# Expert weights and decays spread over the partitions by a DMA through DRAM in place of matmuls with the identity

## What was changed

For expert stages 1 to 7, the sync queue stores the two columns of weights to DRAM, waits for both stores to land, and loads them back with a broadcast over 128 partitions; stage 0 keeps its matmuls. For all eight recurrent stages the decays take the same way, and their matmuls with the float32 identity and VectorE's copies go. A store writes 512 separate elements, of 2 bytes for a weight and of 4 bytes for a decay.

```diff
@@ -65,8 +65,10 @@
     xnT_d = nc.dram_tensor("xnT", [NS, 128, KC * T], BF16, kind="Internal").ap()
     g_d = nc.dram_tensor("g_scr", [S, DM], F32, kind="Internal").ap()
 
+    w_d = nc.dram_tensor("w_scr", [NS, 2, 1, T], BF16, kind="Internal").ap()
+    a_d = nc.dram_tensor("a_scr", [NS, 1, T], F32, kind="Internal").ap()
+
     idb_d = nc.inline_tensor(np.eye(128, dtype=bfnp), name="c_idb").ap()
-    idf_d = nc.inline_tensor(np.eye(128, dtype=np.float32), name="c_idf").ap()
 
     row = np.arange(128) % 32
     cst = np.zeros((128, 8), np.float32)
...
@@ -228,6 +231,32 @@
                 def g_store(i):
                     e.wait_ge(sl_done, i + 1)
                     e.dma_start(out=g_d[i * 128:(i + 1) * 128, :], in_=gt[i % 2][:]).then_inc(g_out[i % 2], 16)
+
+                def w_store(s):
+
+                    e.wait_ge(gate_done, s + 1)
+                    with nc.allow_non_contiguous_dma("512 weights each"):
+                        for j, w in enumerate((w1c, w2c)):
+                            e.dma_start(out=w_d[s, j].rearrange("o (b p) -> (o p) b", p=128),
+                                        in_=w[:]).then_inc(w_out, 16)
+
+                def w_load(s):
+                    e.wait_ge(w_out, 32 * s)
+                    e.wait_ge(m1_done, NG * s)
+                    e.wait_ge(v_done, NG * s)
+                    e.dma_start(out=w1r[:], in_=w_d[s, 0].broadcast_to([128, T])).then_inc(w_in, 16)
+                    e.dma_start(out=w2r[:], in_=w_d[s, 1].broadcast_to([128, T])).then_inc(w_in, 16)
+
+                def a_spread(s):
+
+                    e.wait_ge(a_done, s + 1)
+                    with nc.allow_non_contiguous_dma("512 decays"):
+                        e.dma_start(out=a_d[s].rearrange("o (b p) -> (o p) b", p=128),
+                                    in_=acl[:]).then_inc(a_out, 16)
+                    e.wait_ge(a_out, 16 * (s + 1))
+                    if s >= 2:
+                        e.wait_ge(h_done, MC * (s - 1))
+                    e.dma_start(out=arep[s % 2][:], in_=a_d[s].broadcast_to([128, T])).then_inc(ar_in[s % 2], 16)
 
                 def end_load(i):
                     if i >= 2:
...
@@ -268,6 +296,12 @@
                         x_load(4 * (s + 2))
                         x_load(4 * (s + 2) + 1)
                     for p in range(1, 4):
+                        if p == 3:
+                            if s + 1 < NS:
+                                w_store(s + 1)
+                                w_load(s + 1)
+                            else:
+                                a_spread(0)
                         g_store(4 * s + p)
 
                 e.wait_ge(g_out[0], 16 * NB // 2)
@@ -278,6 +312,8 @@
                 end_load(1)
                 for i in range(NB):
                     s, p = divmod(i, 4)
+                    if p == 0 and s + 1 < NS:
+                        a_spread(s + 1)
                     e.wait_ge(o_done, i + 1)
                     e.dma_start(out=out_d[i * 128:(i + 1) * 128, :], in_=xl[i % 2][:]).then_inc(o_out[i % 2], 16)
                     if p == 0 and s + 2 < NS:
@@ -370,12 +406,13 @@
                     for b in range(4):
                         c = slice(b * 128, (b + 1) * 128)
                         for j in range(4):
-                            e.matmul(bank(b0)[32 * j:32 * j + 32, c], llm[:, b * 32:(b + 1) * 32],
+                            i = e.matmul(bank(b0)[32 * j:32 * j + 32, c], llm[:, b * 32:(b + 1) * 32],
                                      idb[:], start=True, stop=True, tile_position=(0, 32 * j))
-                        e.matmul(bank(b0 + 1)[:, c], w1c[:, b:b + 1].broadcast_to([128, 128]), idb[:],
-                                 start=True, stop=True)
-                        i = e.matmul(bank(b0 + 2)[:, c], w2c[:, b:b + 1].broadcast_to([128, 128]), idb[:],
+                        if s == 0:
+                            e.matmul(bank(b0 + 1)[:, c], w1c[:, b:b + 1].broadcast_to([128, 128]), idb[:],
                                      start=True, stop=True)
+                            i = e.matmul(bank(b0 + 2)[:, c], w2c[:, b:b + 1].broadcast_to([128, 128]), idb[:],
+                                         start=True, stop=True)
                     i.then_inc(pre_mm, 1)
 
                 def low_rank(g, w, first):
@@ -402,7 +439,7 @@
                 def wpro(s):
                     e.wait_ge(xn2_in[s % 2], 16 * (s // 2 + 1))
                     if s:
-                        e.wait_ge(arep_done, s)
+                        e.wait_ge(na4_done, s)
                     else:
                         e.wait_ge(fold_done, KC)
                         e.wait_ge(sl_done, 4 * (NS - 1) + 2)
@@ -419,14 +456,6 @@
                             i = e.matmul(bank(MISC)[:, b:b + 1], xnT[s % 2][:, c:c + 128], wdl[:, kc:kc + 1],
                                          start=(kc == 0), stop=(kc == KC - 1))
                     i.then_inc(dl_mm, 1)
-
-                def decay(s):
-                    e.wait_ge(na4_done, s + 1)
-                    e.wait_ge(a_done, s + 1)
-                    for b in range(4):
-                        i = e.matmul(bank(MISC)[:, b * 128:(b + 1) * 128],
-                                     acl[:, b:b + 1].broadcast_to([128, 128]), idf[:], start=True, stop=True)
-                    i.then_inc(ar_mm, 1)
 
 
                 e.wait_ge(idb_in, 16)
@@ -498,8 +527,6 @@
                                 wpro(0)
                             elif p == 2 and fc == 16:
                                 delta(0)
-                            elif p == 3 and fc == 8:
-                                decay(0)
                             for h in range(2):
                                 i = e.matmul(bank(b0 + h), hw[:, fc * T + p * 128:fc * T + (p + 1) * 128],
                                              WoT[:, fc * 1024 + h * 512:fc * 1024 + (h + 1) * 512],
...
@@ -568,8 +595,6 @@
                                              W_out[:, kc * 1024 + h * 512:kc * 1024 + (h + 1) * 512],
                                              start=(kc == 0), stop=(kc == MC - 1))
                         i.then_inc(out_mm, 1)
-                        if p == 1 and s + 1 < NS:
-                            decay(s + 1)
 
             @blk.scalar
             def _(e):
@@ -604,9 +629,10 @@
                     if s:
                         e.wait_ge(l2_mm, NG * s)
                         e.wait_ge(v_done, NG * s)
-                    e.activation(lr[:], bank(b0), AF.Copy)
-                    e.activation(w1r[:], bank(b0 + 1), AF.Copy)
-                    e.activation(w2r[:], bank(b0 + 2), AF.Copy).then_inc(pre_done, 1)
+                    if s == 0:
+                        e.activation(w1r[:], bank(b0 + 1), AF.Copy)
+                        e.activation(w2r[:], bank(b0 + 2), AF.Copy)
+                    e.activation(lr[:], bank(b0), AF.Copy).then_inc(pre_done, 1)
 
                 def silu_out(i):
                     e.wait_ge(dn_mm, i + 1)
@@ -630,7 +656,7 @@
                     e.activation(dsm[3][:], dsm[2][:], AF.Ln, bias=1.0).then_inc(ln_done, 1)
                     e.wait_ge(sp_done, s + 1)
                     if s:
-                        e.wait_ge(ar_mm, s)
+                        e.wait_ge(a_out, 16 * s)
                     else:
                         e.wait_ge(nac_done, 1)
                     e.activation(acl[:], dsm[4][:], AF.Exp, scale=nac[:]).then_inc(a_done, 1)
...
@@ -787,6 +813,8 @@
                     step(e.reciprocal(gcol[1][:], gcol[0][:]))
                     step(e.tensor_tensor(v3(gsm[2]), v3(gsm[1]), bcast(gcol[1]), op=ALU.mult))
                     pick(gsm[2], gsm[4])
+                    if s >= 2:
+                        e.wait_ge(w_out, 32 * (s - 1))
                     step(e.tensor_copy(w1c[:], gcol[1][:]))
                     step(low_mask(gsm[4], 0))
                     step(e.scalar_tensor_tensor(gsm[2][:], gsm[4][:], -4.0, gsm[2][:], op0=ALU.mult, op1=ALU.add))
@@ -813,12 +841,6 @@
                     e.wait_ge(ln_done, s + 1)
                     e.wait_ge(na4_done, s + 1)
                     e.tensor_tensor(dsm[4][:], dsm[0][:], dsm[3][:], op=ALU.add).then_inc(sp_done, 1)
-
-                def decay_rep(s):
-                    e.wait_ge(ar_mm, s + 1)
-                    if s >= 2:
-                        e.wait_ge(h_done, MC * (s - 1))
-                    e.tensor_copy(arep[s % 2][:], bank(MISC)).then_inc(arep_done, 1)
 
                 def b_times(c):
                     mc = c % MC
@@ -870,6 +892,8 @@
                 w2b = w2r[:].unsqueeze(1).broadcast_to([128, 4, T])
                 for s in range(NS):
                     e.wait_ge(pre_done, s + 1)
+                    if s:
+                        e.wait_ge(w_in, 32 * s)
                     for g in range(NG):
                         gg = NG * s + g
                         hv = hw[:, g * 4 * T:(g + 1) * 4 * T]
@@ -901,7 +925,6 @@
```

(15 more changed lines are left out.)

## The program it belongs to

```python
xn = layernorm(x)
# recurrent branch
xi, z = split(xn @ W_in)                      # 2 x 2048
proj = xi @ W_xp                              # 1 + 64 + 64
a = exp(softplus(proj[:, :1]) * -exp(A_log))  # one decay per position
h = scan(h_t = a_t * h_{t-1} + (B_raw @ W_B) * xi)
s = ((C_raw @ W_C) * h + D * xi) * silu(z) @ W_out
# expert branch: 4 experts share Wi and Wo, each adds a rank-4 term; top 2
w = top2(softmax(xn @ Wg.T + bg))             # two weights per position
g = silu(sum_e w_e * relu(xn @ Wi.T + low_e @ B_e) @ Wo.T)
out = x + s * g
```

## Baseline

| what | value |
|---|---|
| time, median of 3 runs | 1783.39 us (1783.3 to 1785.31) |
| profiled execution, its own time | 1783.95 us |
| span of its slowest core | 1782.4 us |
| TensorE (PE) busy | 1724.7 us, 97% of the span |
| VectorE (DVE) busy | 972.9 us, 55% |
| ScalarE (ACT) busy | 446.6 us, 25% |
| chain of waits, share of TensorE | 96% |
| TensorE's longest waits in total | 8.9 us for the first load of `WoT`, 13.7 us for the identity at the start |
| 512 KB store of `out`, median from issue to landing | 3.0 us |
| 512 KB load of `g_scr`, the same | 3.8 us |

### Its profile

The page is one execution under the profiler, slowest core; times in us unless marked ns, Lnnn a source line. Parts: engine busy times, 40 slices in busy tenths (PEclk is TensorE's granted clock), DMA queues, the critical chain, the costliest instruction groups (busy, mean ns, idle before and its releaser), DMA issues.

```text
span 1782.4 us, 25598 instructions; the slowest of 8 cores (1779.2 to 1782.4 us)
## 1 busy us (share of the span) xinstructions
PE 1724.7 (97%) x8977; PEld 763.5 (43%) x9152; DVE 972.9 (55%) x1259; ACT 446.6 (25%) x671; POOL 46.5 (3%) x84
## 2 busy tenths in 40 slices
PE   4969999999999999999999999999999999999998
PEld 2324444444444444444444544444444444444443
DVE  3721631733615506327225067786869595959595
ACT  2202222222222222222222123231313131313130
POOL 5000000000000000000002100000000000000000
PEclk9989999999999999999999999999999999999999
DMA  9992102011021020110159771304040404040302
GB/s 186 176 149 83 36 15 81 24 72 38 11 83 36 13 83 24 39 57 24 60 107 154 142 146 30 144 3 164 1 166 1 166 1 165 2 153 13 119 25 95
DMA packets 44638, 137.62 MB, mean 77 GB/s; under 512 B 4960, under 2 KB 5088, under 8 KB 42464
## 3 DMA queue, kind: packets, MB, share of 16 engines
q1 hardware_dynamic: 26208, 100.79, 16.2%
q0 software_dynamic: 18304, 35.18, 12.8%
HBM read 129.18 MB, written 41.94 MB: 96 GB/s over the span
## 4 chain that ended last, share of the span: by engine, by line
PE 96%; issue 1%; DMA 1%; another core or an unknown queue 1%; DVE 0%; ACT 0%; SPq 0%; DVEq 0%; ACTq 0%
PE ps L534 25%; PE ps L460 25%; PE ps L504 25%; PE ps L567 12%; PE ps L384 2%; PE ps L545 2%; DMA gt<-x 1%; PE ps L410 1%; PE ps L348 1%; PE ps L398 0%; PE ps L427 0%; PE ps L362 0%; PE ps L419 0%; PE ps L373 0%
## 5 line engine op out<-in xcount | busy, mean ns | idle before, releaser
L460 PE MATMUL ps<-xnT,WiT 128*128 128x512 bf16 x1993 | 460.8, 381 | 6.7 <-ACT w2r L609 2.2
L534 PE MATMUL ps<-xnT,W_in 128*128 128x512 bf16 x2000 | 462.8, 380 | 3.5 <-issue 1.3
L504 PE MATMUL ps<-WoT,hw 128*128 128x512 bf16 x1999 | 449.7, 382 | 11.8 <-DMA WoT<-wo_t 8.9
L504 PEld LDWEIGHTS ps<-WoT,hw 128*128 128x128 bf16 x2048 | 198.6, 98 | 247.1 <-issue 19.7
L460 PEld LDWEIGHTS ps<-xnT,WiT 128*128 128x128 bf16 x2048 | 191.8, 98 | 245.6 <-issue 32.4
L534 PEld LDWEIGHTS ps<-xnT,W_in 128*128 128x128 bf16 x2048 | 189.3, 98 | 238.8 <-issue 29.0
L879 DVE TENSOR_TENSOR hw<-u,w1r 128x2048 bf16<-128x2048 bf16 x64 | 78.4, 1225 | 318.5 <-ACT u L663 318.5
L567 PE MATMUL ps<-W_out,ych 128*128 128x512 bf16 x1001 | 221.1, 379 | 1.2
L663 ACT ACTIVATE u<-ps 128x2048 bf16<-128x2048 f32 x64 | 120.1, 1877 | 259.8 <-PE ps L384 259.8
L885 DVE SCALAR_TENSOR_TENSOR vv<-ps,w2r 128x2048 bf16<-128x2048 f32 x64 | 146.6, 2291 | 30.6 <-PE ps L384 30.3
L567 PEld LDWEIGHTS ps<-W_out,ych 128*128 128x128 bf16 x1024 | 100.2, 98 | 119.2
(11 more groups left out here) (87 smaller groups left out, 696.2 us busy)
## 6 DMA issues: line engine op xcount, KB each, us to landing
xnT<-xnT SPq DMA_DIRECT2D x16, 1024.0 KB, 6.5
g_scr<-gt SPq DMA_DIRECT2D x32, 512.0 KB, 2.7
gld<-g_scr SPq DMA_DIRECT2D x32, 512.0 KB, 3.8
xl<-x SPq DMA_DIRECT2D x32, 512.0 KB, 4.9
out<-xl SPq DMA_DIRECT2D x32, 512.0 KB, 3.0
xld<-x SPq DMA_DIRECT2D x30, 512.0 KB, 5.9
WiT<-wi_t POOLq DMA_DIRECT2D x32, 256.0 KB, 25.0
WoT<-wo_t POOLq DMA_DIRECT2D x4, 2048.0 KB, 75.3
```

The lines of the kernel that those rows point to most:

```text
L460: i = e.matmul(P[g % 2][:, j * 512:(j + 1) * 512], WiT[:, c:c + 128], x[:, kc * T:(kc + 1) * T], start=(kc == 0), stop=(kc == KC - 1))
L504: i = e.matmul(bank(b0 + h), hw[:, fc * T + p * 128:fc * T + (p + 1) * 128], WoT[:, fc * 1024 + h * 512:fc * 1024 + (h + 1) * 512], start= ...
L534: i = e.matmul(bank(XZ[q % 3]), W_in[:, c:c + 128], x[:, kc * T:(kc + 1) * T], start=(kc == 0), stop=(kc == KC - 1))
```

## A guess before measuring

The prediction took TensorE, busy 97% of the span, to bound the kernel. Removing decay matmuls (8.4 us) and weight matmuls (4.5 us) would save about 13 us, with no waits added, giving 1770.5 us, between 1766 and 1779.

## On the chip

Run time went up by 13.9%.

The change makes the kernel slower: 2029.82 us against 1783.47 us (medians of five runs each), a ratio of 1.1385 (95% interval 1.1371 to 1.1398). The profiled execution took 2028.5 us, with a span of 2027.0 us on its slowest core.

A forecast was written before the change was run, and what follows sets the result against it.

The forecast's parts named there:

- the landing time of a store and a load: New DRAM trips on the sync queue: ordinary stores land in about 3 us; at 6 to 10 us per trip nobody waits.
- The estimate of the time in hand: Expert hand-over: weights can leave after the eviction at 890.98 and are first needed at 915.64, nearly 24 us.
- the 26 us that the scan left: Recurrent stages: decays are ready about 1664.4 and the scan wants them at 1691.07, 26 us for store and load.
- The queue's wait ahead of the output store: Sync queue, recurrent stages: the decay store's wait may push the next loads a few microseconds, for which VectorE has slack.
- The strongest counter-case: 512 separate elements exceed 26 us or delay output-stage loads; 2 us TensorE wait in fifteen rounds, about 1800 us; slower: 0.07.
- the matmuls taken away: TensorE's queue: decay matmuls give 8.4 us over eight stages, expert weight matmuls 4.5 us, together about 13 us.
- the prediction's bound: Expert prelude: weight matmuls hold at most 0.21 us per block; four blocks in seven stages, at most 5.9 us.

## Afterwards

### Why the prediction was wrong

**The main cause.** The change stores 512 weights of 2 bytes, or 512 decays of 4 bytes, as separate elements, and neighbours in DRAM come from different partitions. Such dense stores land late: a pair of weight stores took 21.9 us and a decay store 16.7 us on the slowest core. With the same elements 64 bytes apart they took 2.6 and 2.1 us, and with the loads reading other, older rows the kernel ran in 1768.9 us instead of 2029.8 us, faster than the 1784.2 us of the kernel before. With the stores left dense and only the loads turned to older rows it took 1896.1 us, so of the 261 us between, 127 us hang on the spacing of the elements and 134 us on reading back rows that the dense stores have just written (one run for each of the two variants).

**The step that failed: the landing time of a store and a load.** The prediction took ordinary 512 KB stores, about 3 us, as the measure for a store of 1 or 2 KB, and allowed 6 to 10 us for a whole round trip of store and load. The trip of the weights took 43 us (862.7 to 905.9 us). The estimate of the time in hand, 24 us for the weights, nearly held: VectorE wanted them 22 us after the stores, at about 884.5 us, and got them 21 us later, and TensorE stood for 20.9 us. It is the size of the trip that was wrong, by a factor of four to seven. The decays' trip, 16.7 us for the store and 6.5 us for the load, was also over the estimate, but mostly within the 26 us that the scan left. Bytes were no measure for the stores: 512 elements of the same size cost about an eighth as much when they lay 64 bytes apart.

**The load was mis-sized as well.** The second load of a weight pair landed after 18.5 us. With the stores left as they were and the loads turned to old rows it took 4.8 us, and with no stores 8.0 us. So it was not the broadcast that was slow, but the reading of a row that the dense writes had just touched. With four values written side by side, the load of the row just written took 4.6 us and the kernel 1779.4 us. These are figures of the slowest core of each run. On four other cores of the change the load took 5.2 to 5.6 us and the stores 28.6 to 33.2 us, and TensorE waited nearly as long for the weights (122.5 to 133.9 us in all, against 135.8 us). How stores and loads share the lateness is open.

**The queue's wait ahead of the output store.** The prediction expected it to push the next loads by a few microseconds, for which VectorE has slack. The wait was 16.7 us on average, and the slack was not enough: TensorE waited 78 us in all for VectorE to free a PSUM bank. The picture of a queue that stands behind its own wait was also too narrow. When the decays went through ScalarE's queue, the output store left at once, but in one hand-over the queue waited 15.2 us for it to land, beside 3.0 us before, and the kernel took 1877.8 us. The Trainium skill, "DMA: Bandwidth & Descriptors", section "Queues, rings and completion order", says that the semaphore increment of a transfer lands only after every earlier write from the same DMA engine, across its queues; this run agrees, with those 15.2 us.

**The strongest counter-case was named and priced too low.** The prediction saw that 512 separate elements might take too long, with 2 us of TensorE wait in each of fifteen rounds and about 1800 us. The mechanism was right. The wait was some 19 us in each of seven expert hand-overs (135.8 / 7) and 11 us in each recurrent one (78.2 / 7), with the granted clock at its 1.2 GHz level (0.50) while TensorE stood. A term with no row in the trace (no store of that form was in it) should have had a wide range of its own and a larger chance than 7%.

**What held: the matmuls taken away.** The prediction's sum for them was 13 us. With fast stores (64 bytes apart) the kernel was 15.3 us faster than the one before, and with no stores 12.1 us (ratio 0.9933, 0.9916 to 0.995). The eight decay matmuls of a stage cost the 1.05 us that their row showed. The weight matmuls were worth more than the prediction's bound, four times 0.21 us, 0.84 us for a stage. From the first low-rank matmul to the next down-projection matmul it was 1.46 us before, by these lines of the kernel before, and 0.34 us after (860.94 to 861.28), so 1.12 us:

```profile
890.76 0.24 PE L373 MATMUL ps<-idb,llm 128*32 128x128 bf16 x4
...
892.22 2.11 PE L504 MATMUL ps<-WoT,hw 128*128 128x512 bf16 x9
```

The 16 low-rank matmuls, no longer split by full-width ones, run closer together; the interval between two blocks missed that.

**What a rule on small transfers would have said.** The Trainium skill, same page, section "Specifications", says that below 512 bytes the DMA does a read-modify-write. This case shows that smallness is not enough: stores with the same 2 and 4 byte elements, spread by 64 bytes, landed in 2 to 3 us. That writes close together wait for each other's read-modify-write would fit the runs, but no run shows the memory's side, nor how large a piece of memory such writes would share.

### What to carry to other kernels

A store of separate elements has to be priced by how densely its writes lie in DRAM, not by its bytes or packets. Counted per 64 bytes, 16 decays or 32 weights took 17 to 22 us on the slowest core here, 4 or 8 writes took 3.5 to 7.6 us, one took 2 to 3 us. Such a store also delays the landing of other stores, on another queue too (15.2 us instead of 3.0 us), and on some cores the reading of its own row (18.5 us instead of 4.8 us). Where the trace has no transfer of the form that a change adds, measure that form alone before summing what it replaces; a layout that keeps each partition's values side by side cut the waits to a third or less, though a kernel that then gets its values back in order was not tried.

### What was not expected of the hardware

- The packets of two dense weight stores, issued at 862.7 and 863.1 us, are over within about 5 us by the records (the DMA engines' share is 0.00 from 868 to 872 us), and the queue goes on only at 884.0 us, 16 us after that.
- From the waits of the slowest cores, less 2 us for a store without neighbours, a write costs about 0.4 to 0.9 us for each that lies in its 64 bytes (an estimate: (21.9 - 2) / 32 = 0.6, (16.7 - 2) / 16 = 0.9, (7.6 - 2) / 8 = 0.7, (3.5 - 2) / 4 = 0.4). Other cores would give other figures (a decay store took 8.7 us on core 5), and the 64 bytes are taken from the spacing tried.
- Cores divide the round trip differently: in the change core 0 waited 21.9 us for a weight pair and 18.5 us for its loads, core 1 33.2 us (232.2 / 7) and 5.6 us, nearly the same sum (core 1's lines):

```profile
SPq L244 <- DMA w_scr<-w2c: 232.2, 7, 37.5
...
w2r<-w_scr SPq DMA_DIRECT2D x7, 128.0 KB, 5.6
```

- In each of the pairs of cores 0 and 1, 2 and 3, 4 and 5, 6 and 7, one core waited longer for its weight stores than the other (19.9 to 24.3 us and 28.6 to 33.2 us). Whether the two cores of a pair hold each other up was not tried, by running on one of them alone, and what sets the division is open.
